# Reordering the batches of every second tile in a DLRM interaction kernel, and moving first-layer products, one-hots and one layer-2 product with them

## The chip, the cores and the metric

One Trainium2 chip, one core of it. The metric is the device time of one execution in microseconds, the median of several. Before the change it is 418.92 us (3 runs, 417.96 to 420.29). All times below are of the kernel before.

## What is computed

A recommendation tower over 2048 samples. Per sample, 26 rows of 128 numbers are looked up in 26 tables (one of 125,000 rows, the others of 12,500, 1,250 or 1,000), all pairwise dot products among the 26 rows and the dense feature vector are formed, and three dense layers follow:

```python
e = stack([tbl_0[ids[:, 0]], ..., tbl_25[ids[:, 25]]], axis=1)      # 2048 x 26 x 128
sd = einsum('bfd,bd->bf', e, dense)                                 # 26 products with the dense row
ss = einsum('bfd,bgd->bfg', e, e)                                   # upper triangle: 325 products
z = concatenate([dense, sd, pairs(ss), dense], axis=1)              # 607 numbers
h = maximum(z @ W_top1 + b_top1, 0)                                 # 512
h = maximum(h @ W_top2 + b_top2, 0)                                 # 256
y = h @ W_top3                                                      # 1
```

## The kernel before, in words

The 2048 samples are 16 tiles of 128. Two tiles make a pair k: the even tile 2k (u=0) and the odd one 2k+1 (u=1). Pairs 0 and 7 are unrolled, pairs 1 to 6 are a loop; each engine runs its own program of the same shape (`over_pairs`, L218).

For one tile the rows of all features must stand transposed in `feats[u]`. They come in two ways. **Cold** features (19, in five groups of `COLD_GROUPS`, L14: 4, 4, 4, 4 and 3) are gathered row by row: GpSimd issues one indirect DMA per feature and tile (L323), TensorE transposes them (`transposes`, L588, records at L594). **Hot** features (7, in `HOT_PAIRS`, L13: 2, 2, 2 and 1) come from small tables held in SBUF: VectorE writes one-hot columns (`make_onehot`, L362, records at L381), one instruction for each chunk of 125 table rows (8, 8, 8 and 10 chunks), and TensorE multiplies table by one-hots (`onehot_products`, L571, records at L583; 32, 32, 32 and 20 matmuls). One hot batch serves both tiles of its pair. Two one-hot buffers are used in turn: that of hot batch i is written only once the products of hot batch i-2 are done.

So TensorE works through 14 **batches** a pair, each into one of two PSUM banks `tp0` and `tp1`, in turn. `BATCHES` (L87) sets the order: hot 0, cold 0, hot 1, cold 1, hot 2, cold 2, hot 3, cold 3, cold 4 for the even tile, then cold 0 to 4 of the odd one. The place in that list, odd or even, names the bank (`bank_and_turn`, L96). A batch starts only when ScalarE has copied the batch before it in the same bank out to `feats` (`bank_free`, L566; ScalarE: `empty_cold`, `empty_hot`, L496 to 508, records at L494). ScalarE takes the batches in the same order. Before a tile's batches it also copies the last dot products of the tile before (`copy_grams`) and the dense rows (`place_dense`, L517).

After its batches a tile has four **gram** steps (`gram_half`, L606, records at L613): 16 matmuls each into PSUM `gp0` or `gp1`; VectorE (L345) and ScalarE (L494) copy one half of each step's result to `dots`. Gram step h waits for the copies of step h-2. The first gram step also waits until the last two batches of the tile have been copied to `feats` (`gram_wait`, L598). SyncE then packs `dots` into `z[u]` with 11 DMAs (`pack`, L292).

The dense layers run two tiles behind. Layer 1 of tile t-2 is four chunks of 8 matmuls (`layer1_chunk`, L622, records at L623 and L625), placed behind batches of tile t: behind the cold batches 0, 1, 2 and 4 (`LAYER1_AFTER`, L109), in the last tile behind 0, 1, 2 and 2. ScalarE applies the bias and ReLU (`relu1`, L510), layer 2 (`layer2`, L639, at L635, 16 matmuls) follows gram step 0, layer 3 gram step 2. In the last tile layer 2 of tile 13 stands between cold batches 2 and 3 (L673), with `relu1` on ScalarE at the same place (L546).

VectorE's program for a pair (L464): one-hots 2 and 3 of pair k; stage the row numbers of tile 2k+2 behind the even tile's last cold batch (`next_rows`, L410); gram copies of the even tile, with `relu2` inside; one-hots 0 and 1 of pair k+1; stage the numbers of tile 2k+3; gram copies of the odd tile. SyncE reloads the broadcast row numbers of the hot features (912 KB) once all four one-hot batches of a pair are written, then packs the even and the odd tile.

Of the kernel before, what the change touches and what calls it, by code (L numbers as in the profile page):

```python
# [44 lines left out]
def build(nc, io):  # L45
# [18 lines left out]
    hot = [f for pair in HOT_PAIRS for f in pair]  # L64
# [4 lines left out]
    HOT, NH, NC = len(hot), len(HOT_PAIRS), len(COLD_GROUPS)  # L69
# [3 lines left out]
    chunks = [chunks_of[pair[0]] for pair in HOT_PAIRS]  # L73
# [10 lines left out]

    BATCHES = []  # L87
    for i in range(NC):
        if i < NH:
            BATCHES.append(("hot", i))  # L90
        BATCHES.append((0, i))
    BATCHES += [(1, i) for i in range(NC)]
    EACH = len(BATCHES) // 2
    assert len(BATCHES) % 2 == 0

    def bank_and_turn(k, kind, i):  # L96
        n = BATCHES.index((kind, i))
        return n % 2, EACH * k + n // 2
# [7 lines left out]
    pieces, zrows = pair_pieces(NF)  # L106
    ZC = len(zrows)
    assert ZC == -(-PAIRS // P)
    LAYER1_AFTER = (0, 1, 2, 4)  # L109
    LAYER1_AFTER_LAST = (0, 1, 2, 2)  # L110

    QUEUES = ("sp", "act", "pool")
# [15 lines left out]
    with ctx:  # L128
# [98 lines left out]
        def there(t):  # L227

            return not isinstance(t, int) or 0 <= t < TILES
# [126 lines left out]
        def _(dve):  # L356
# [2 lines left out]
            def stage_rows(u, t):  # L359
                copy(idx[u][:, :], ids[:, bass.ds(t * FIELDS, FIELDS)]).then_inc(idx_staged, 1)  # L360

            def make_onehot(k, i):  # L362

                v, turn = slot_and_turn(k, i)

                found = hot_ids[0:K, ids_at[i]:ids_at[i + 1]].rearrange("k (r n) -> k r n", r=ROWS)
                found = found[:, :, :wide[i] // ROWS]
                if isinstance(k, int) and k == 0:
                    if i == 0:
                        dve.wait_ge(first_hot_ids_loaded, 16)  # L370
                    else:
                        dve.wait_ge(hot_ids_loaded, 16)
                elif i == 0:
                    dve.wait_ge(hot_ids_loaded, 16 * (k + 1))
                if not isinstance(turn, int) or turn > 0:

                    b, before = bank_and_turn(k, "hot", i - 2) if i > 1 else bank_and_turn(k - 1, "hot", NH - 2 + i)
                    dve.wait_ge(tp_ready[b], before + 1)
                for c in range(chunks[i]):
                    to = onehot[v][:, c * wide[i]:(c + 1) * wide[i]].rearrange("k (r n) -> k r n", r=ROWS)  # L380
                    made = dve.tensor_scalar(to, found, row_of32[0:K, c:c + 1], None, ALU.is_equal)  # L381
                made.then_inc(onehot_ready[v], 1)

            dve.sem_inc(gram_copied_dve, 2)
            dve.wait_ge(first_ids_loaded, 16)
# [31 lines left out]
            def copy_grams(u, t):  # L417
                for h in range(HALVES):

                    dve.wait_ge(gram_ready, HALVES * t + h + 1)  # L420
                    copy_gram(copy, u, h, (0, 1)).then_inc(gram_copied_dve, 1)
                    if h == 0 and there(t - 2) and there(t + 1):
                        relu2(t - 2)
                if not there(t + 1):
                    relu2(t - 2)
# [7 lines left out]
            def next_ids_and_tiles(k):  # L433
                next_rows(0, k)
                copy_grams(0, 2 * k)
                if there(2 * k + 2):
                    for i in range(2):
                        make_onehot(k + 1, i)
                next_rows(1, k)
                copy_grams(1, 2 * k + 1)  # L440

            def pair0(k):
                for s in range(2):
# [44 lines left out]
        @block.scalar  # L488
        def _(act):
            act.sem_inc(gram_copied_act, 2)  # L490
            act.wait_ge(setup_done, 4)

            def copy(dst, src):
                return act.activation(dst, src, ACT.Copy)  # L494

            def empty_cold(k, u, i):  # L496
                b, turn = bank_and_turn(k, u, i)
                act.wait_ge(tp_ready[b], turn + 1)
                copy_features(copy, u, tp[b][:, :].rearrange("d (f b) -> d f b", b=P), COLD_GROUPS[i]) \
                    .then_inc(tp_copied[b], 1)  # L500

            def empty_hot(k, i):
                b, turn = bank_and_turn(k, "hot", i)
                act.wait_ge(tp_ready[b], turn + 1)
                for u in range(2):
                    last = copy_features(copy, u, tp[b][:, :].rearrange("d (f u b) -> d u f b", u=2, b=P)[:, u],
                                         HOT_PAIRS[i])
                last.then_inc(tp_copied[b], 1)

            def relu1(t):  # L510

                act.wait_ge(h1_ready, t + 1)
                for c in range(C1):
                    act.activation(h1[:, c * P:(c + 1) * P], h1p[:, c * P:(c + 1) * P], ACT.Relu,  # L514
                                   bias=b1[:, c:c + 1]).then_inc(h1_relu, 1)

            def place_dense(u, t):  # L517

                copy(feats[u][:, 0:(P - 1) * PAD + 1:PAD], dense[:, bass.ds(t * P, P)]).then_inc(dense_placed, 1)

            def copy_grams(u, t):
                for h in range(HALVES):

                    act.wait_ge(gram_ready, HALVES * t + h + 1)
                    copy_gram(copy, u, h, (2, 3)).then_inc(gram_copied_act, 1)

            def split_step(s):

                act.wait_ge(table_loaded[s], 16 * 2)
                copy(table_of(parts[0], s), staged[s]).then_inc(rounded, 1)  # L530

            def pair(k):
                for u in range(2):
                    t = 2 * k + u
                    if isinstance(t, int) and t == 0:
                        for s in range(6):
                            split_step(s)
                        act.wait_ge(dense_loaded, 16)
                    place_dense(u, t)
                    for i in range(NC):  # L540
                        if u == 0 and i < NH:
                            empty_hot(k, i)
                            if isinstance(k, int) and k == 0 and i == 0:
                                for s in range(6, HOT):
                                    split_step(s)
                        if i == NC - 2 and not there(t + 1):  # L546
                            relu1(t - 2)
                        empty_cold(k, u, i)
                    if there(t - 2) and there(t + 1):
                        relu1(t - 2)  # L550
                    copy_grams(u, t)

            def weights_here():
                act.wait_ge(weights_loaded, 16 * len(weight_loads))

            over_pairs(act, pair, None, weights_here)
            pack_last(act, "act")

            for c in range(0, C1, 2):
                act.wait_ge(last_h1_ready, c + 1)  # L560
                act.activation(h1[:, c * P:(c + 1) * P], last_h1p(c), ACT.Relu, bias=b1[:, c:c + 1]) \
                   .then_inc(h1_relu, 1)

        @block.tensor
        def _(pe):
# [32 lines left out]
            def gram_wait(u, k, t):  # L598

                pe.wait_ge(dense_placed, t + 1)  # L600

                for i in (NC - 2, NC - 1):
                    b, turn = bank_and_turn(k, u, i)
                    pe.wait_ge(tp_copied[b], turn + 1)

            def gram_half(u, t, h):  # L606
# [59 lines left out]
            def pair(k):  # L666
                for u in range(2):
                    t = 2 * k + u
                    behind = there(t - 2)
                    for i in range(NC):  # L670
                        if u == 0 and i < NH:
                            onehot_products(k, i)
                        if i == NC - 2 and not there(t + 1):  # L673

                            layer2(t - 2)
                        transposes(k, u, i)
                        if i == 0 and behind:
                            layer1_wait(u, k - 1)
                        for c in range(C1):
                            if behind and (LAYER1_AFTER if there(t + 1) else LAYER1_AFTER_LAST)[c] == i:  # L680
                                last = layer1_chunk(u, t - 2, c, h1p[:, c * P:(c + 1) * P])
                                if c == C1 - 1:
                                    last.then_inc(h1_ready, 1)
                    gram_wait(u, k, t)
                    for h in range(HALVES):
                        gram_half(u, t, h)
                        if behind and there(t + 1):

                            if h == 0:
                                layer2(t - 2)  # L690
                            if h == 2:
                                layer3(t - 2)
# [97 lines left out]
```

## Time and profile before

| what | value |
|---|---|
| median of 3 runs | 418.92 us |
| the profiled execution's own time | 419.3 us |
| span of its trace | 417.5 us |
| TensorE busy, matmul | 365.6 us, 88% |
| TensorE busy, weight load | 354.6 us, 85% |
| VectorE busy | 266.7 us, 64% |
| ScalarE busy | 208.5 us, 50% |
| GpSimd busy | 294.9 us, 71% |
| mean granted TensorE clock | 0.975 |
| chain that ended last | TensorE 58%, VectorE 19%, GpSimd 9%, issue 8%, ScalarE 3% |

Engine names in the profile: PE is TensorE's matmul side, PEld its weight load, DVE VectorE, ACT ScalarE, POOL GpSimd, SP SyncE. A line of a timeline gives the start, the time from the first start to the last end of merged neighbours, the engine, the line of the kernel, operation, output and input, the count, and in brackets the idle time of that engine just before and what ended it. Matmuls are pipelined, so one batch's last end lies about 0.2 us behind the start of the next batch.

### The profile page before, as it was taken

How to read it: one execution, taken by the hardware profiler on the slowest of the kernel's cores; microseconds unless marked ns; L12 is line 12 of the kernel's file. 1: busy time of each engine (PE TensorE's matmuls, PEld its weight loads, DVE VectorE, ACT ScalarE, POOL GpSimd, SP SyncE). 2: the span in 40 equal slices, each digit the busy share in tenths (PEclk: the TensorE clock that was granted, in tenths of full speed). 3: DMA queues.
4: the chain of work that ended last, by engine and by line, in shares of the span. 5: the costliest groups of instructions: out<-in, count | busy, mean ns of one | idle time of the engine just before them, and what ended most of it. 6: DMA issues, size and time to landing. Idle time of an engine off the chain costs nothing.

```text
span 417.5 us, 8249 instructions
## 1 busy us (share of the span) xinstructions
PE 365.6 (88%) x3058; PEld 354.6 (85%) x3058; DVE 266.7 (64%) x497; ACT 208.5 (50%) x386; POOL 294.9 (71%) x314
## 2 busy tenths in 40 slices
PE   0658837999999998999999998999999998999797
PEld 0657737999889998999889988999889988989696
DVE  5984546935968289735967289735967289725063
ACT  2254645255743584455643583455643583455540
POOL 5877777777777777777777777777777777777110
PEclk9969968899999999999999999999999999999999
DMA  7996122242223322241223322242223322221100
GB/s 201 278 311 206 52 72 58 68 143 55 70 60 68 138 65 60 68 146 51 69 61 82 122 68 58 68 147 51 69 64 99 103 69 57 70 57 52 39 14 7
DMA packets 21248, 37.51 MB, mean 90 GB/s; under 512 B 7465, under 2 KB 13575, under 8 KB 21234
## 3 DMA queue, kind: packets, MB, share of 16 engines
q0 software_dynamic: 9824, 19.97, 17.9%
q1 hardware_dynamic: 11236, 17.29, 13.6%
q8 instruction: 9, 0.15, 0.2%
q10 hardware_dynamic: 174, 0.07, 0.1%
q14 instruction: 5, 0.04, 0.0%
HBM read 34.21 MB, written 0.01 MB: 82 GB/s over the span
## 4 chain that ended last, share of the span: by engine, by line
PE 58%; DVE 19%; POOL 9%; issue 8%; ACT 3%; DMA 1%; DVEq 0%; POOLq 0%
PE tp L583 24%; PE gp L613 19%; DVE onehot L381 14%; POOL rows L323 9%; PE h1p L625 5%; PE h2p L635 4%; DVE dots L345 3%; PE tp L594 3%; ACT feats L494 3%; PE h1p L623 2%; DMA rows<-in_tbl,idx 1%; DVE h L400 1%; PE gp L716 1%; DVE h2w L404 0%; DMA ids_all<-in_ids 0%
## 5 line engine op out<-in xcount | busy, mean ns | idle before, releaser
L323 POOL DMA_INDIRECT rows<-in_tbl,idx x304 | 292.4, 962 | 94.5 <-issue 90.9
L381 DVE TENSOR_SCALAR onehot<-hot_ids,row_of 125x516 fp32r<-125x516 int32 (+1 forms) x272 | 159.3, 659 | 17.8 <-PE tp L583 15.7
L494 ACT ACTIVATE feats<-tp 128x256 f32<-128x256 f32 (+2 forms) x176 | 103.2, 728 | 91.5 <-PE tp L583 80.4
L583 PE MATMUL tp<-onehot,table_part 125*128 125x256 f32 x928 | 123.6, 293 | 22.9 <-DVE table_part L430 19.2
L583 PEld LDWEIGHTS tp<-onehot,table_part 125*128 125x128 f32 x928 | 117.4, 198 | 24.4 <-issue 23.7
L613 PE MATMUL gp<-feats 128*123 128x104 f32 x1024 | 122.1, 275 | 15.9 <-ACT feats L494 9.1
L613 PEld LDWEIGHTS gp<-feats 128*123 128x123 f32 x1024 | 116.0, 191 | 20.3 <-issue 13.3
L494 ACT ACTIVATE dots<-gp 27x208 f32<-27x208 f32 x128 | 76.4, 597 | 85.5 <-PE gp L613 84.7
L345 DVE COPY dots<-gp 27x208 f32<-27x208 f32 x128 | 74.1, 579 | 68.5 <-PE gp L613 67.1
L594 PE MATMUL tp<-ident,rows 128*128 128x128 f32 x304 | 47.0, 277 | 9.0 <-ACT feats L494 4.3
L625 PE MATMUL h1p<-z,w1z 126*128 126x128 f32 x360 | 50.0, 274 | 0.0
L594 PEld LDWEIGHTS tp<-ident,rows 128*128 128x128 f32 x304 | 34.5, 142 | 13.6 <-issue 5.7
L625 PEld LDWEIGHTS h1p<-z,w1z 126*128 126x128 f32 x360 | 45.0, 191 | 0.0
L360 DVE COPY idx<-ids_all 128x26 int32 (+1 forms) x16 | 3.3, 205 | 49.2 <-PE tp L594 46.7
L635 PE MATMUL h2p<-h,w 128*128 128x128 f32 x248 | 30.8, 277 | 1.6 <-ACT h L514 1.2
L635 PEld LDWEIGHTS h2p<-h,w 128*128 128x128 f32 x248 | 29.0, 192 | 1.8 <-ACT h L514 1.4
L623 PE MATMUL h1p<-dense,w1d 128*128 (+1 forms) x120 | 23.2, 275 | 0.0
L623 PEld LDWEIGHTS h1p<-dense,w1d 128*128 128x128 f32 x120 | 18.1, 191 | 0.0
L514 ACT ACTIVATE h<-h1p,vectors 128x128 f32<-128x128 f32 x56 | 15.8, 370 | 0.8 <-PE h1p L625 0.7
L400 DVE TENSOR_SCALAR h<-h2p,vectors 128x128 f32<-128x128 f32 x30 | 9.2, 347 | 7.0 <-PE h2p L635 6.8
L259 POOL DMA_DIRECT2D z<-dots x3 | 1.8, 611 | 16.3 <-ACT dots L494 16.3
L494 ACT ACTIVATE feats<-dense 128x128 f32 (+1 forms) x16 | 7.2, 452 | 0.2
(38 smaller groups left out, 53.9 us busy)
## 6 DMA issues: line engine op xcount, KB each, us to landing
hot_ids<-in_hot_ids SPq DMA_DIRECT2D x7, 912.0 KB
rows<-in_tbl,idx POOLq DMA_INDIRECT x304, 2.5
rows<-in_tbl SPq DMA_DIRECT2D x2, 448.0 KB
dots<-in_tbl SPq DMA_DIRECT2D x2, 448.0 KB
w1z<-in_W_pairs SPq DMA_DIRECT2D x1, 768.0 KB, 9.5
hot_ids<-in_hot_ids SPq DMA_DIRECT2D x1, 652.5 KB
dense<-in_dense_by_tile SPq DMA_DIRECT2D x1, 640.0 KB, 4.0
z<-dots SPq DMA_DIRECT2D x16, 39.0 KB
```

The source lines that it names most:

```text
L323: pool.indirect_dma_start(rows[u][:, row_at[f] * D:(row_at[f] + 1) * D], None, io[f"tbl_{f - 1}"][:, :], bass.IndirectOffsetOnAxis(idx[u][ ...
L345: last = copy(dst[:, h * HALF:(h + 1) * HALF, :, j], src[j * PAD:j * PAD + NF, :, j * (NF - 1):(j + 1) * (NF - 1)])
L381: made = dve.tensor_scalar(to, found, row_of32[0:K, c:c + 1], None, ALU.is_equal)
L400: dve.tensor_scalar(h2[:, c * P:(c + 1) * P], h2p[:, c * P:(c + 1) * P], b2[:, c:c + 1], 0.0, ALU.add, ALU.max).then_inc(h2_relu, 1)
L494: return act.activation(dst, src, ACT.Copy)
L514: act.activation(h1[:, c * P:(c + 1) * P], h1p[:, c * P:(c + 1) * P], ACT.Relu, bias=b1[:, c:c + 1]).then_inc(h1_relu, 1)
L583: last = pe.matmul(tp[b][:, m * 2 * P:(m + 1) * 2 * P], part[:, rows_at:rows_at + D], onehot[v][:, hots:hots + 2 * P], start=c == 0 and n ...
L594: last = pe.transpose(tp[b][:, m * P:(m + 1) * P], rows[u][:, row_at[f] * D:(row_at[f] + 1) * D], ident[:, :])
L613: last = pe.matmul(gp[h % 2][0:P - PAD + NF, c * P:c * P + PER * (NF - 1)], feats[u][:, b * PAD:(b + PER - 1) * PAD + NF], batch[:, b:b + ...
L623: pe.matmul(out, w1d[:, c * P:(c + 1) * P], dense[:, bass.ds(t * P, P)], start=True, stop=False)
L625: last = pe.matmul(out, w1z[0:zrows[q], q * N1 + c * P:q * N1 + (c + 1) * P], z[u][0:zrows[q], q * P:(q + 1) * P], start=False, stop=q == ...
L635: last = pe.matmul(out, w2[:, q * N2 + c * P:q * N2 + (c + 1) * P], h1[:, q * P:(q + 1) * P], start=q == 0, stop=q == C1 - 1)
```

## The change

The even tile's order becomes cold 0, cold 1, hot 0, cold 2, hot 1, cold 3, hot 2, cold 4, hot 3; the odd tile's stays. Layer-1 chunks now go by the place n in a tile's list: in the even tile behind n = 1, 3, 8, 8 (behind cold 1, cold 2, and two behind hot 3), in the odd tile behind cold 1, 2, 3 and 4. The wait for the packed products goes along to the first chunk. One-hot 1 of the next pair is written in two steps, three chunks before the odd tile's gram copies and five behind them. In the last tile layer 2 of tile 13 is issued behind all five cold batches. In the first tile ScalarE splits four tables before the first batches and two more behind cold 1.

```diff
-    BATCHES = []
-    for i in range(NC):
-        if i < NH:
-            BATCHES.append(("hot", i))
-        BATCHES.append((0, i))
-    BATCHES += [(1, i) for i in range(NC)]
+    OF_EVEN = [(0, 0)]
+    for i in range(NH):
+        OF_EVEN += [(0, i + 1), ("hot", i)]
+    assert NC == NH + 1
+    OF_TILE = OF_EVEN, [(1, i) for i in range(NC)]
+    BATCHES = OF_TILE[0] + OF_TILE[1]
...
-    LAYER1_AFTER = (0, 1, 2, 4)
+    LAYER1_AFTER = (1, 3, 8, 8), (1, 2, 3, 4)
     LAYER1_AFTER_LAST = (0, 1, 2, 2)
...
-            def make_onehot(k, i):
+            def make_onehot(k, i, first=0, end=None):
...
-                for c in range(chunks[i]):
+                end = chunks[i] if end is None else end
+                for c in range(first, end):
...
-                made.then_inc(onehot_ready[v], 1)
+                if end == chunks[i]:
+                    made.then_inc(onehot_ready[v], 1)
...
                 copy_grams(0, 2 * k)
                 if there(2 * k + 2):
-                    for i in range(2):
-                        make_onehot(k + 1, i)
+                    make_onehot(k + 1, 0)
+                    make_onehot(k + 1, 1, 0, 3)
                 next_rows(1, k)
                 copy_grams(1, 2 * k + 1)
+                if there(2 * k + 2):
+                    make_onehot(k + 1, 1, 3)
...
-                        for s in range(6):
+                        for s in range(4):
                             split_step(s)
...
-                    for i in range(NC):
-                        if u == 0 and i < NH:
+                    for kind, i in OF_TILE[u]:
+                        if kind == "hot":
                             empty_hot(k, i)
...
                         empty_cold(k, u, i)
+                        if isinstance(t, int) and t == 0 and i == 1:
+                            for s in range(4, 6):
+                                split_step(s)
...
-                for i in (NC - 2, NC - 1):
-                    b, turn = bank_and_turn(k, u, i)
+                for kind, i in OF_TILE[u][-2:]:
+                    b, turn = bank_and_turn(k, kind, i)
                     pe.wait_ge(tp_copied[b], turn + 1)
...
-                    for i in range(NC):
-                        if u == 0 and i < NH:
+                    after = LAYER1_AFTER[u] if there(t + 1) else LAYER1_AFTER_LAST
+                    for n, (kind, i) in enumerate(OF_TILE[u]):
+                        if kind == "hot":
                             onehot_products(k, i)
-                        if i == NC - 2 and not there(t + 1):
-
-                            layer2(t - 2)
-                        transposes(k, u, i)
-                        if i == 0 and behind:
+                        else:
+                            transposes(k, u, i)
+                        if n == after[0] and behind:
                             layer1_wait(u, k - 1)
                         for c in range(C1):
-                            if behind and (LAYER1_AFTER if there(t + 1) else LAYER1_AFTER_LAST)[c] == i:
+                            if behind and after[c] == n:
                                 last = layer1_chunk(u, t - 2, c, h1p[:, c * P:(c + 1) * P])
                                 if c == C1 - 1:
                                     last.then_inc(h1_ready, 1)
+                    if not there(t + 1):
+                        layer2(t - 2)
                     gram_wait(u, k, t)
```

## Rows read from the trace of the kernel before

**Rows 1.** Timeline of TensorE, even tile of pair 4, batches to the first gram step

```profile
214.06 4.02 PE L583 MATMUL tp<-onehot,table_part 125*128 125x256 f32 x32
217.91 0.60 PE L594 MATMUL tp<-ident,rows 128*128 128x128 f32 x4
218.35 0.39 PE L623 MATMUL h1p<-dense,w1d 128*128 x2
...
219.26 4.07 PE L583 MATMUL tp<-onehot,table_part 125*128 125x256 f32 x32
...
229.67 2.65 PE L583 MATMUL tp<-onehot,table_part 125*128 125x256 f32 x20
...
234.76 1.94 PE L613 MATMUL gp<-feats 128*123 128x104 f32 x16 [0.31 <-ACT feats L494]
```

**Rows 2.** Timeline of TensorE, odd tile of pair 4, up to pair 5's first batch

```profile
243.71 0.60 PE L594 MATMUL tp<-ident,rows 128*128 128x128 f32 x4
...
246.66 0.63 PE L594 MATMUL tp<-ident,rows 128*128 128x128 f32 x4
...
248.01 1.06 PE L594 MATMUL tp<-ident,rows 128*128 128x128 f32 x7
...
250.75 1.94 PE L613 MATMUL gp<-feats 128*123 128x104 f32 x16 [0.78 <-ACT feats L494]
...
256.91 1.97 PE L613 MATMUL gp<-feats 128*123 128x104 f32 x16 [0.72 <-DVE dots L345]
...
261.06 4.02 PE L583 MATMUL tp<-onehot,table_part 125*128 125x256 f32 x32
```

**Rows 3.** Timeline of TensorE, pair 0 (no layer 1 there) and pair 1's first batch

```profile
33.31 4.03 PE L583 MATMUL tp<-onehot,table_part 125*128 125x256 f32 x32 [0.74 <-issue]
...
38.50 2.60 PE L583 MATMUL tp<-onehot,table_part 125*128 125x256 f32 x20 [0.72 <-issue]
...
50.40 1.04 PE L594 MATMUL tp<-ident,rows 128*128 128x128 f32 x8
53.28 0.63 PE L594 MATMUL tp<-ident,rows 128*128 128x128 f32 x4 [1.84 <-ACT feats L494]
...
58.70 0.90 PE L594 MATMUL tp<-ident,rows 128*128 128x128 f32 x3 [3.89 <-DMA rows<-in_tbl,idx]
...
72.25 5.49 PE L583 MATMUL tp<-onehot,table_part 125*128 125x256 f32 x32 [2.30 <-DVE w1d L461]
```

**Rows 4.** Timeline of ScalarE in pair 4: dense rows, and the odd tile's copies

```profile
215.65 0.44 ACT L494 ACTIVATE feats<-dense 128x128 f32 x1
...
245.43 2.98 ACT L494 ACTIVATE feats<-tp 128x512 f32<-128x512 f32 x3
248.65 1.74 ACT L494 ACTIVATE feats<-tp 128x256 f32<-128x256 f32 x4 [0.24 <-issue]
```

**Rows 5.** Timeline of VectorE in pair 4

```profile
218.11 9.31 DVE L381 TENSOR_SCALAR onehot<-hot_ids,row_of 125x516 fp32r<-125x516 int32 x18 [2.53 <-PE tp L583]
...
244.95 10.58 DVE L381 TENSOR_SCALAR onehot<-hot_ids,row_of 125x516 fp32r<-125x516 int32 x16
...
255.85 1.01 DVE L345 COPY dots<-gp 27x208 f32<-27x208 f32 x2
```

**Rows 6.** GpSimd: groups of instructions in 165.27 to 353 us, and the last gather

```profile
L323 POOL DMA_INDIRECT rows<-in_tbl,idx x151 | 142.9, 946 | 46.0 <-issue 44.8 <-DVE idx L360 1.2
...
387.46 0.95 POOL L323 DMA_INDIRECT rows<-in_tbl,idx  x1 [0.30 <-issue]
```

**Rows 7.** The page's DMA issues: count, KB, median us to landing

```profile
rows<-in_tbl,idx POOLq DMA_INDIRECT x304, 2.5
```

**Rows 8.** Timeline of TensorE in the last tile

```profile
389.11 0.83 PE L625 MATMUL h1p<-z,w1z 126*128 126x128 f32 x6
391.18 2.05 PE L635 MATMUL h2p<-h,w 128*128 128x128 f32 x16 [1.23 <-ACT h L514]
...
395.58 7.10 PE L613 MATMUL gp<-feats 128*123 128x104 f32 x64 [1.59 <-ACT feats L494]
```

More of the change, by code:

```diff
@@ L545, in pair @@
                                     split_step(s)
+                            continue
                         if i == NC - 2 and not there(t + 1):
```

## The prediction

> **What bounds the kernel now.** I read the page's table of busy time first: TensorE leads by far, and the chain that ended last runs mostly through it. Its times are sums over stages, so I then read TensorE's timeline over one pair of tiles from the loop. There every gap is seen with what ended it, and the distance between two starts is what a stage costs.
>
> The even tile of pair 4 goes from 214.06 to its first gram step at 234.76, in 20.70 us [rows 1]. Its grams end where the odd tile begins, at 243.71 [rows 2], 8.95 later. The odd tile's batches take 7.04, to 250.75, and its grams 10.31, to 261.06. A pair is 47.0 us. The odd tile's grams run 1.36 us over the even tile's. VectorE writes 16 one-hot chunks from 244.95 to 255.53 and only then copies gram results, at 255.85 [rows 5], five microseconds behind the first gram step, so gram step 2 starts only at 256.91, behind a gap that VectorE ended [rows 2].
>
> Second, I looked for what the PSUM banks cost. Hot 0 starts at 214.06, cold 0 at 217.91, the layer-1 chunk at 218.35, hot 1 at 219.26 [rows 1]: the products take 3.85, a cold batch 0.44, a chunk 0.91, together 5.20. Pair 0 has no layer 1, yet its two hot batches at 33.31 and 38.50 are 5.19 apart, with idle gaps of 0.74 and 0.72 in front of them [rows 3]. Hot batches share one bank, and ScalarE must have emptied it. So the distance from one hot batch to the next is 5.2 us with or without a chunk between them: today's chunks lie in a hole that the bank makes.
>
> Third, GpSimd. In the loop 151 gathers take 142.9 busy and 46.0 idle [rows 6], 1.25 us each, 47.5 us for a pair's 38, a little more than TensorE's pair. Gathers run ahead of TensorE by an amount that now shrinks by half a microsecond a pair, and the last is issued at 387.46 and lands 2.5 later [rows 6, 7].
>
> **The change part by part.** Let T be the time at which the even tile's batches may begin (214.06 in pair 4).
>
> *Start of the even tile.* Cold 0, cold 1 and a chunk take 0.44 + 0.44 + 0.91 = 1.8 us. Then hot 0 wants the bank of cold 0, which ScalarE empties only after the last gram copies and the dense rows. Odd tiles already begin so: third batch 2.88 behind the first in pair 0 [rows 3], 2.95 in pair 4 with a chunk between [rows 2]. ScalarE is some 0.2 later in an even tile, since the dense copy starts at 215.65 there [rows 4], 1.6 behind T, and at about 1.2 in an odd tile. I take 3.2 for T to hot 0, bounds 2.9 and 3.4. Before, hot 0 was at T.
>
> *Hot 0 to hot 3.* Between hot 0 and hot 1 lie cold 2 and a chunk, as before: 5.2. Between hot 1 and hot 2 only cold 3, between hot 2 and hot 3 only cold 4: still 5.2 each, now with holes of 0.9 and 1.0, as in pair 0 [rows 3]. Together 15.6, the same as before (229.67 less 214.06 is 15.61).
>
> *Hot 3 to the grams.* Hot 3 has 20 matmuls, 2.5 us (2.65 to its last end, less the 0.17 overlap). Behind it stand two chunks, 1.8. ScalarE's two small copies of hot 3 end under them, so the waits ahead of the grams, 0.31 of them at 234.76, go. ReLU, about 1.2, lies under gram step 0. That is 4.3 from hot 3 to the grams, against 5.09 now.
>
> Sum: 3.2 + 15.6 + 4.3 = 23.1 against 20.7, **+2.4 us per even tile**. The reason in one sentence: two chunks leave holes that stay open and are paid for again at the end, and the tile's start gets a wait of 1.4.
>
> Here a rule speaks against the change. The Trainium skill, Perfetto Trace Analysis, section Matmuls, wants independent groups to rotate through PSUM banks so that the copying out of one overlaps the matmuls of the next. The order here keeps the rotation, but leaves 0.44 us of cover for some 1.3 of emptying. By the rule alone, were rotation enough, the holes would cost nothing and the tile would be 1.9 shorter; pair 0 shows otherwise.
>
> *Odd tile, start.* The third batch starts at 2.95 as before, bound by ScalarE (three large copies, 245.43 to 248.41 [rows 4]). With its chunk moved behind it, cold 3 starts at 4.3, as now (248.01). Then comes a chunk, so cold 4 is at 5.6 and its last transpose ends at 6.15; the two copies of such a batch take 0.87 (half of 1.74 [rows 4]), and the gram step starts about 0.35 behind them as now: 7.35 against 7.04, **+0.3**.
>
> *Odd tile, grams.* VectorE writes 11 chunks in place of 16. At 0.66 each (10.58 by 16 [rows 5]) that is 7.3 us from 1.25 behind the tile's start, to 8.55; the row numbers add 0.3. Gram step 0 now ends at about 9.3, so all copies come on time and the grams take 8.95 as in the even tile: **-1.36**. The other five chunks, 3.3 us, follow the last gram copy and are done 4.9 behind T; hot 1 wants them at 8.4.
>
> *One-hots 2 and 3.* One-hot 2 can start only when hot 0's products are done, now at T + 7.2; its eight chunks take 5.3, so T + 12.5, and hot 2 wants it at T + 13.6. One-hot 3 starts at T + 12.5 too and takes 4.0 (9.31 less 5.3 [rows 5]), to T + 16.5, wanted at T + 18.8. Both are covered, the first by 1.1 only. If that cover goes, each microsecond is one per even tile.
>
> *Queues.* SyncE reloads the row numbers some 3 us later, with 17 us to go before the next one-hot. Its packs keep their place behind the gram copies; the wait for them now stands behind the second batch, later than before. GpSimd: cold batches of the even tile are wanted earlier, cold 1 by 9 us. The eighth gather of tile 14 is 30 before the last, 37.5 us, so issued at 349.9 and there at 352.4; T of pair 7 is about 354.9. That is 2.5 of cover at the worst place, and it grows when TensorE slows. Cost nothing.
>
> *Pair 0.* Its order and the table splits move, but tile 1's last cold batch waits 3.89 us for gathered rows at 58.70 [rows 3] and will still do so: nothing, with up to 3.9 us of slip hidden. **Pair 1** starts at a lowered clock (its hot 0 takes 5.49 in place of 4.0 [rows 3]), at which cold 0, cold 1 and the chunk fill the wait of 1.4 by themselves: +1.0 there, bounds 0 and 2.4.
>
> *Last tile.* Layer 2 of tile 13 waits 1.23 us for its ReLU, from the chunks' end to 391.18, and the last two batches and their copies come only behind it, grams at 395.58 [rows 8]. Now those batches run in the 1.2 us; their rows land at 389.96, in time. ScalarE copies them after the ReLU, under layer 2, which ends at 393.0; grams at about 393.15: **-2.4**. What follows shifts with it: tile 14's packs were issued nine microseconds before layer 1 wants them.
>
> Sum: pair 1 +1.0; six even tiles at +2.4, +14.4; six odd tiles at 0.3 - 1.36, -6.3; the end -2.4. Total **+6.7 us**. Against the profiled execution's 419.3 that is 426.0; the median of the runs is 0.4 lower, so I predict **425.6**.
>
> **Rivals.** (a) *The holes are filled and it is faster.* Were the bank free as soon as TensorE asks, an even tile would be 19.7 long, 1.0 under today's, and with -6.3 and -2.4 the sum is near -15. But gathers end it there: cold 4 of tile 15 can't start before 389.96, its copies and the gram step follow at about 391.3 against 395.58, so at most -4.3, about 414.6. It decides where an even tile loses less than 1.2 us. For it speaks that ScalarE is half idle and copies as soon as it can; against it the 5.19 of pair 0 and the 2.95 of odd tiles. Chance 0.05.
>
> (b) *Loss and gain cancel.* The even tile loses 1.2, give or take 0.3, because the start costs less than 3.2: the result lies within 2.1 us, at 419. Chance 0.07.
>
> (c) *VectorE becomes the bound.* If gram copies in the odd tile stay late, or one-hot 2 misses its cover by half a microsecond, either the 1.36 isn't regained (+8.2) or each even tile takes 0.5 more (+3.5). Together up to 437; the likelier single misses give 429 to 434. For it speaks the cover of 1.1; against it that both sums come from steady rows. Chance 0.13.
>
> (d) *Part of the change doesn't do what it says*: the end gains nothing, because tile 15's rows or copies hold it. Then 428, inside my range.
>
> **How the numbers follow.** The forecast has 0.75, and with its unknowns (T to hot 0 by 0.3 over seven tiles, pair 1 by 1.2, the end by 1) it spans 422 to 429. I let the range go from 421.5 to 430, which leaves out (a), (b) and the far part of (c), some 0.18. About 0.5%, 2.1 us, is what a measurement of this kernel can tell from no change. Faster 0.05, same 0.07, slower 0.88.
>
> **What would show it.** In the loop of the changed trace: third batch of the even tile 3.2 behind the first, with a gap ended by ScalarE; hot batches 5.2 apart, with gaps of about 0.7 by the record before hot 2 and hot 3; first gram step 23.1 behind the first batch; no gap ended by VectorE in odd grams, 8.95 long; a pair of 48.4 us; grams of tile 15 two microseconds behind its last chunk plus layer 2. The forecast is wrong if hot batches come closer than 5.0, or if one-hots end gaps before hot 2.

## The result, and the profile after

The changed kernel takes 422.77 us in the median of ten runs, against 418.77 for the kernel before in ten runs. One of the changed kernel's ten took 554.49 us at a mean granted clock of 0.67 and is left out of the ratio. The ratio is 1.0087, with a 95% interval of 1.0063 to 1.0111: slower by 0.9%, or 3.6 us (the two medians lie 4.0 apart). The profiled execution took 420.95, with a span of 419.1. It is the fastest of the changed kernel's runs, 1.8 under its median, while that of before (419.3) was near its median. So the two traces are only 1.65 apart, and a reader must not expect them to add up to 3.6.

The part of the timeline of TensorE in the changed kernel that answers to [rows 1], the even tile of pair 4, to its first gram step (columns as before: start, length, engine, line, operation, count, idle time ahead and what ended it):

```profile
212.88 1.04 PE L604 MATMUL tp<-ident,rows 128*128 128x128 f32 x8
213.75 0.39 PE L633 MATMUL h1p<-dense,w1d 128*128 x2
...
215.93 4.02 PE L593 MATMUL tp<-onehot,table_part 125*128 125x256 f32 x32 [1.12 <-ACT feats L500]
219.79 0.60 PE L604 MATMUL tp<-ident,rows 128*128 128x128 f32 x4
220.22 0.39 PE L633 MATMUL h1p<-dense,w1d 128*128 x2
...
221.13 4.03 PE L593 MATMUL tp<-onehot,table_part 125*128 125x256 f32 x32
225.00 0.60 PE L604 MATMUL tp<-ident,rows 128*128 128x128 f32 x4
226.31 4.01 PE L593 MATMUL tp<-onehot,table_part 125*128 125x256 f32 x32 [0.70 <-ACT feats L500]
230.15 0.49 PE L604 MATMUL tp<-ident,rows 128*128 128x128 f32 x3
231.43 2.63 PE L593 MATMUL tp<-onehot,table_part 125*128 125x256 f32 x20 [0.79 <-ACT feats L500]
...
235.68 1.87 PE L623 MATMUL gp<-feats 128*123 128x104 f32 x16
```

Three idle gaps are new, each ended by ScalarE's copy out of the bank: 1.12 before hot 0, 0.70 before hot 2, 0.79 before hot 3. Hot 0 starts 3.05 behind the first batch. The hot batches are 5.20, 5.18 and 5.12 apart, whether a chunk stands between them (the first distance) or not (the other two). The gap ahead of the grams is gone. First batch to grams is 22.80, where it was 20.70.

What hot 0 waits for is on ScalarE's timeline:

```profile
213.08 1.27 ACT L500 ACTIVATE dots<-gp 27x208 f32<-27x208 f32 x2 [0.69 <-PE gp L623]
214.38 0.43 ACT L500 ACTIVATE feats<-dense 128x128 f32 x1
214.83 2.01 ACT L500 ACTIVATE feats<-tp 128x512 f32<-128x512 f32 x2
```

The last gram copies of the tile before and the dense rows keep ScalarE until 214.81. Only then does it copy cold 0, about one of the 2.01 us, and hot 0 starts at 215.93.

The odd tile, and pair 5's first batch, which answer to [rows 2]:

```profile
244.56 1.04 PE L604 MATMUL tp<-ident,rows 128*128 128x128 f32 x8
...
247.48 0.63 PE L604 MATMUL tp<-ident,rows 128*128 128x128 f32 x4 [0.99 <-ACT feats L500]
...
251.90 1.94 PE L623 MATMUL gp<-feats 128*123 128x104 f32 x16 [0.34 <-ACT feats L500]
...
260.84 1.04 PE L604 MATMUL tp<-ident,rows 128*128 128x128 f32 x8
```

Batches to grams take 7.34 (7.04 before), the grams 8.94 (10.31 before), with no gap that VectorE ends. VectorE's timeline says why, against [rows 5]:

```profile
245.81 7.29 DVE L384 TENSOR_SCALAR onehot<-hot_ids,row_of 125x516 fp32r<-125x516 int32 x11
253.03 0.16 DVE L362 COPY idx<-ids_all 128x26 int32 x1
253.87 1.25 DVE L347 COPY dots<-gp 27x208 f32<-27x208 f32 x2 [0.69 <-PE gp L623]
```

Eleven chunks end at 253.10, and now VectorE waits 0.69 for the gram step, not the other way about. One-hots 2 and 3 come in time:

```profile
219.99 9.31 DVE L384 TENSOR_SCALAR onehot<-hot_ids,row_of 125x516 fp32r<-125x516 int32 x18 [2.24 <-issue]
```

They begin 7.1 behind the tile's start, as worked out, and no gap of TensorE in the loop is ended by them. The last tile, against [rows 8]:

```profile
393.34 0.83 PE L635 MATMUL h1p<-z,w1z 126*128 126x128 f32 x6
394.01 0.93 PE L604 MATMUL tp<-ident,rows 128*128 128x128 f32 x7
395.40 2.05 PE L645 MATMUL h2p<-h,w 128*128 128x128 f32 x16 [0.47 <-ACT h L520]
397.29 7.03 PE L623 MATMUL gp<-feats 128*123 128x104 f32 x64
```

The last seven transposes now run in layer 2's wait, and the grams start 8.45 behind the tile's first batch (388.84) in place of 10.94 (384.64 to 395.58).

Added up over the two traces, in us:

| term | forecast | measured in the two traces |
|---|---|---|
| even tile, first batch to grams, pairs 2 to 7 | 6 x 2.4 = +14.4 | +13.1 (2.15 in pairs 2 to 6, 2.32 in the last) |
| the same, pair 1 | +1.0 | -0.6 |
| odd tile, first batch to grams, pairs 1 to 6 | 6 x 0.3 = +1.8 | +1.8 |
| odd tile's grams, pairs 1 to 6 | 6 x 1.36 = -8.2 | -7.5 |
| even tile's grams, seven | 0 | -0.5 |
| last tile, first batch to grams, and what follows | -2.4 | -2.5 |
| start of pair 1 | 0 | -2.1 (72.25 to 70.15) |
| sum | +6.7 | +1.65 |

### The profile page after: what moved, and what is told of

The parts are those of the page before. It is cut to its first block, busy times and chain, and to the rows that moved or that the text cites. A ratio compares the mean times of both kernels' runs of the same rounds, so it can differ in the third digit from the quotient of the medians.

```text
span 419.1 us, 8248 instructions
## 1 busy us (share of the span) xinstructions
PE 357.8 (85%) x3058; PEld 347.9 (83%) x3058; DVE 270.7 (65%) x497; ACT 215.7 (51%) x386; POOL 294.6 (70%) x314
## 4 chain that ended last, share of the span: by engine, by line
PE 72%; ACT 10%; POOL 9%; issue 6%; DMA 1%; DVE 1%; ACTq 0%; POOLq 0%
PE gp L623 26%; PE tp L593 24%; POOL rows L325 9%; ACT feats L500 8%; PE h1p L635 7%; PE h2p L645 7%; PE tp L604 3%; PE h1p L633 2%; ACT dots L500 2%; PE gp L727 1%; DMA rows<-in_tbl,idx 1%; PE h2p L658 0%; DMA ids_all<-in_ids 0%; DVE dots L347 0%; ACT h L520 0%
## 5 line engine op out<-in xcount | busy, mean ns | idle before, releaser
L500 ACT ACTIVATE feats<-tp 128x256 f32<-128x256 f32 (+2 forms) x176 | 106.0, 729 | 100.2 <-PE tp L593 87.0
L347 DVE COPY dots<-gp 27x208 f32<-27x208 f32 x128 | 78.0, 609 | 97.0 <-PE gp L623 95.5
L593 PE MATMUL tp<-onehot,table_part 125*128 125x256 f32 x928 | 118.5, 285 | 19.0 <-ACT feats L500 17.4
L593 PEld LDWEIGHTS tp<-onehot,table_part 125*128 125x128 f32 x928 | 112.2, 190 | 24.3 <-ACT feats L500 18.3
L623 PE MATMUL gp<-feats 128*123 128x104 f32 x1024 | 119.4, 273 | 4.0 <-issue 2.6
L500 ACT ACTIVATE dots<-gp 27x208 f32<-27x208 f32 x128 | 79.9, 624 | 68.0 <-PE gp L623 66.1
L604 PE MATMUL tp<-ident,rows 128*128 128x128 f32 x304 | 45.7, 280 | 35.1 <-DMA rows<-in_tbl,idx 24.6
```

What stands on the lines that cost most here:

```text
L347: last = copy(dst[:, h * HALF:(h + 1) * HALF, :, j], src[j * PAD:j * PAD + NF, :, j * (NF - 1):(j + 1) * (NF - 1)])
L593: last = pe.matmul(tp[b][:, m * 2 * P:(m + 1) * 2 * P], part[:, rows_at:rows_at + D], onehot[v][:, hots:hots + 2 * P], start=c == 0 and n ...
L604: last = pe.transpose(tp[b][:, m * P:(m + 1) * P], rows[u][:, row_at[f] * D:(row_at[f] + 1) * D], ident[:, :])
L623: last = pe.matmul(gp[h % 2][0:P - PAD + NF, c * P:c * P + PER * (NF - 1)], feats[u][:, b * PAD:(b + PER - 1) * PAD + NF], batch[:, b:b + ...
```

## The experiments

All were timed beside the kernel before on the same chip, whose median lay between 418.81 and 419.18. Diffs are against the kernel named, and lines left out of them are marked by dots.

| kernel | median us | ratio to before, 95% interval |
|---|---|---|
| order_only | 430.98 | 1.0277, 1.025 to 1.0304 |
| split_only | 417.69 | 0.9978, 0.9958 to 0.9997 |
| tail_only | 416.86 | 0.9938, 0.9915 to 0.9961 |
| split_tail | 418.15 | 0.9971, 0.9949 to 0.9994 |
| fewer_gathers | 408.89 | 0.9741, 0.9707 to 0.9774 |
| chunks_1358 | 419.07 | 1.0009, 0.9995 to 1.0023 |
| half_copy | 416.62 | 0.9938, 0.9922 to 0.9953 |
| splits_first | 423.91 | 1.0116, 1.0097 to 1.0136 |
| tail_pad40 | 416.88 | 0.9946, 0.9923 to 0.9969 |
| after_pad6 | 423.08 | 1.0125, 1.0091 to 1.016 |
| split_tail_0123 | 416.36 | 0.9948, 0.9926 to 0.9969 |

**order_only**: the new order with its chunks, and nothing else. Against the changed kernel:

```diff
-                    make_onehot(k + 1, 0)
-                    make_onehot(k + 1, 1, 0, 3)
+                    for i in range(2):
+                        make_onehot(k + 1, i)
...
-                if there(2 * k + 2):
-                    make_onehot(k + 1, 1, 3)
...
+                            if i == NC - 2 and not there(t + 1):
+                                layer2(t - 2)
                             transposes(k, u, i)
...
-                    if not there(t + 1):
-                        layer2(t - 2)
```

> The change without its one-hots in two steps and without the move of layer 2 in the last tile: the new order of batches with the new places of the layer-1 chunks alone. My theory: an even tile 2.1 us longer, an odd tile's start 0.3, an odd tile's grams again 10.3 with VectorE's gap: a pair of about 49.3 us, and 7 x 2.1 + 6 x 0.3 less the 1 to 4 us that pair 1 gained = 12 to 15 us over the kernel before, about 431 to 434. Rival: VectorE's delay hides behind the longer odd start, and it is about 426.

It came out 12.2 over the kernel before (430.98 less 418.81), at the low edge of what my theory gave, and well over the rival's 426. The even tiles take 22.8 from first batch to grams, as in the changed kernel. The odd tile's grams:

```profile
256.15 1.94 PE L621 MATMUL gp<-feats 128*123 128x104 f32 x16 [0.34 <-ACT feats L498]
...
261.83 1.97 PE L621 MATMUL gp<-feats 128*123 128x104 f32 x16 [0.23 <-DVE dots L347]
...
266.04 1.04 PE L602 MATMUL tp<-ident,rows 128*128 128x128 f32 x8
```

They take 9.89, not 10.3. The rival had a part of it: the odd tile's longer start hides 0.3 of VectorE's delay. Behind this order the one-hots in two steps are therefore worth 0.95 a pair, 5.7 in all, and with 2.5 from the last tile that is the 8.2 between the medians of this kernel and the changed one.

**chunks_1358**: the third layer-1 chunk back into the hole behind cold 3.

```diff
-    LAYER1_AFTER = (1, 3, 8, 8), (1, 2, 3, 4)
+    LAYER1_AFTER = (1, 3, 5, 8), (1, 2, 3, 4)
```

> The changed kernel with one number different: in the even tile the third layer-1 chunk stands behind cold 3 (between hot 1 and hot 2) in place of at the end. My theory: hot 1 to hot 2 stays at 5.2 us, since the chunk runs in the bank's hole, and the even tile ends 0.9 earlier, 21.9 in place of 22.8: 7 x 0.9 = 6.3 us less, though the gathers take up to 2 of it: 416.5 to 418.5. Rival: the distance is set by products and batches themselves, so the chunk only moves and the time stays at 422.8.

```profile
221.84 4.06 PE L593 MATMUL tp<-onehot,table_part 125*128 125x256 f32 x32
225.73 0.60 PE L604 MATMUL tp<-ident,rows 128*128 128x128 f32 x4
226.17 0.39 PE L633 MATMUL h1p<-dense,w1d 128*128 x2
226.40 0.83 PE L635 MATMUL h1p<-z,w1z 126*128 126x128 f32 x6
227.07 4.02 PE L593 MATMUL tp<-onehot,table_part 125*128 125x256 f32 x32
...
232.21 2.64 PE L593 MATMUL tp<-onehot,table_part 125*128 125x256 f32 x20 [0.79 <-ACT feats L500]
```

Hot 1 to hot 2 is 5.23 with the chunk in it and 5.18 without: the chunk is free there. The even tile takes 22.18 in place of 22.83, 0.65 less and not 0.9: one chunk behind hot 3 no longer covers the whole copying of it. The time is 3.7 under the changed kernel's, a little above my bracket. The rival is out.

**half_copy**: the changed kernel without ScalarE's second copy of every hot batch.

```diff
-                for u in range(2):
+                for u in range(1):
                     last = copy_features(copy, u, tp[b][:, :].rearrange("d (f u b) -> d u f b", u=2, b=P)[:, u],
```

> The changed kernel, which leaves out ScalarE's second copy of each hot batch (the odd tile's half), 0.44 us. VectorE clears that tile once at the start, for 3 to 4 us. My theory: hot 1 to hot 2 and hot 2 to hot 3 fall from about 5.15 to 4.7, hot 0 to hot 1 stays at 5.20 since a chunk fills it, the even tile is 0.9 shorter: about 417 to 419. Rival: hot 2 and hot 3 wait for their one-hots or for the record of the products, and the distances stay.

```profile
221.03 4.02 PE L593 MATMUL tp<-onehot,table_part 125*128 125x256 f32 x32
...
225.74 4.01 PE L593 MATMUL tp<-onehot,table_part 125*128 125x256 f32 x32 [0.26 <-ACT feats L500]
...
230.45 2.63 PE L593 MATMUL tp<-onehot,table_part 125*128 125x256 f32 x20 [0.36 <-ACT feats L500]
```

The two open distances fell to 4.71 and 4.71, from 5.18 and 5.12; hot 0 to hot 1 (215.90 to 221.03) only to 5.13. A shorter emptying shortens the gaps that had no chunk in them. This shows the cause of the two holes: it is ScalarE's copy of the hot batch that the next hot batch waits for. The wait of 1.1 before hot 0 has no run of its own. It stays as it was here (hot 0 starts 3.03 behind the first batch), and its cause is read from ScalarE's timeline above.

**split_only**, against the kernel before: the one-hots in two steps and nothing else.

```diff
...
-                    for i in range(2):
-                        make_onehot(k + 1, i)
+                    make_onehot(k + 1, 0)
+                    make_onehot(k + 1, 1, 0, 3)
                 next_rows(1, k)
                 copy_grams(1, 2 * k + 1)
+                if there(2 * k + 2):
+                    make_onehot(k + 1, 1, 3)
```

> The kernel before with one part of the change: one-hot 1 of the next pair in two steps, three chunks before and five behind the odd tile's gram copies. My theory: in the loop the odd tile's grams take 8.95 us in place of 10.31 and no gap there is ended by VectorE. But TensorE then outruns the gathers (47.5 us a pair), so the odd tile's last cold batch waits for rows from about pair 3 on, and of 6 x 1.36 = 8.2 us only some 1.5 to 3 arrive: about 416.5 to 417.5. Rival: gathers have cover enough, and all 8.2 us arrive, about 410.5. Rival: VectorE only moves its delay to the next even tile (five chunks ahead of one-hots 2 and 3), no change.

The waits of TensorE from 72 us on, in total, number and longest:

```profile
PE tp L598 <- DMA rows<-in_tbl,idx: 6.2, 4, 2.3
```

VectorE's wait on the gram copies is gone and odd grams take 8.9, but a wait for gathered rows has taken its place, 6.2 us. In pair 4 the odd grams take 10.5, at half the clock from 249.2 to 252.7. Of some 7.5 us, 1.1 arrived.

**tail_only**, against the kernel before: layer 2 of tile 13 behind the last batches.

```diff
-                        if i == NC - 2 and not there(t + 1):
-
-                            layer2(t - 2)
                         transposes(k, u, i)
...
+                    if not there(t + 1):
+                        layer2(t - 2)
                     gram_wait(u, k, t)
```

> The kernel before with layer 2 of tile 13 behind all five cold batches of the last tile. My theory: grams of tile 15 start about 8.5 us behind the tile's first batch in place of 10.94, everything behind them shifts with it, -2.4 us, 416.4. Rival: the copies of the last two batches stand behind the ReLU on ScalarE and the grams wait for them as before: no change.

Its last tile goes from first batch to grams in 8.45, and the ratio is worth 2.6 us (the medians lie 2.0 apart). As expected.

**split_tail**: both of these together.

> The kernel before with both the one-hots in two steps and the last tile's layer 2 moved, without the new order of batches. My theory: the parts that gain, without the part that costs; the last cold batch of tile 15 can't start before its rows at about 390.0, so grams there at about 391.5 in place of 395.6: -4, about 414.8, some 8 us under the changed kernel. Rival: the order itself was the gain, and this stays at or above the changed kernel's 422.8.

This expectation missed by over three microseconds: 418.15, and no better than tail_only. Tile 13 in this kernel:

```profile
340.77 0.60 PE L598 MATMUL tp<-ident,rows 128*128 128x128 f32 x4
343.58 0.55 PE L598 MATMUL tp<-ident,rows 128*128 128x128 f32 x3 [2.21 <-DMA rows<-in_tbl,idx]
...
345.36 3.51 PE L617 MATMUL gp<-feats 128*123 128x104 f32 x16 [0.33 <-ACT feats L498]
```

The stretches around it, with the granted clock in the column behind the engines' busy times:

```profile
341.00:345.00 4.00, 1.78 (x15) 1.38 (x13) 4.00 (x8) 2.05 (x5) 3.08 (x4) 1.00 0.29 72
345.30:348.70 3.40, 3.34 (x16) 3.37 (x17) 0.00 (x0) 0.91 (x4) 2.48 (x4) 0.51 0.22 56
348.70:352.00 3.30, 3.30 (x33) 3.30 (x31) 2.47 (x6) 1.26 (x2) 2.61 (x3) 1.00 0.23 60
```

TensorE reaches the last cold batch before its rows and idles for 2.2 us. Behind it a gram step runs at 0.51 of the clock (1.2 of 2.4 GHz) and takes 3.51 us where it takes 1.94. So reaching the gathers' limit can cost more than the wait. It doesn't do so each time: split_only waits 2.28 in pair 4 and 2.27 in pair 6 for the same batch, and only the first is followed by the low clock; here the wait of 1.80 in pair 3 isn't, those of 2.27 in pair 4 and 2.21 in pair 6 are. I had the limit and not its price.

**fewer_gathers**, against split_tail, leaves out two of the 19 gathers of every tile from pair 1 on:

```diff
...
                     for f in group:
+                        if later and f in (1, 5):
+                            continue
                         pool.indirect_dma_start(
...
```

> The kernel split_tail, which leaves out the gathers of features 1 and 5 in all pairs but the first (the old rows are used again), so 34 gathers a pair, 42.5 us. My theory: the gathers were the cap, so now all of it arrives: pairs of about 45.5 us, 6 x 1.36 + 2.4 = 10.6 us under the kernel before, about 408. Rival: the gathers were no cap, and the time is that of split_tail within 0.5 us.

408.89, 9.3 us under split_tail. No row wait is left in the loop, odd grams take 8.88 in every pair, and the last tile starts at 376.7 in place of 385.6. The gathers are the limit of the kernel once TensorE is sped up.

**splits_first**: against the changed kernel. The text on record says that it leaves out half_copy's copies too; the kernel that ran keeps them, so it is to be compared with the changed kernel.

```diff
-                        for s in range(4):
+                        for s in range(6):
                             split_step(s)
...
-                        if isinstance(t, int) and t == 0 and i == 1:
-                            for s in range(4, 6):
-                                split_step(s)
```

> The changed kernel, but half_copy's omission too, with ScalarE splitting six tables before the first batches as in the kernel before. My theory: hot 0 of pair 0 starts some 3 us later than in half_copy, and nothing of it arrives at pair 1, since tile 1's last cold batch waits for its rows at 57 to 59 us either way: the time of half_copy within 1 us. Rival: pair 0's new order is what brings pair 1 forward, from 72.25 to 70.15, and this one comes 2 us later.

Hot 0 of pair 0 starts at 25.41 in place of 22.89 and the first grams at 46.62 in place of 42.83. Tile 1's last batch then waits for no rows at all, and pair 1 starts at 71.68, 1.5 later than in the changed kernel's trace. My statement that nothing of a slip in pair 0 arrives is refuted in part: of 3.8 us, 2.3 was covered. (GpSimd issued tile 1's last gather 1.3 later here too, at 55.80 in place of 54.53, so the run doesn't tell the two apart.) The median is 1.1 over the changed kernel's, with intervals of the two ratios that overlap.

**tail_pad40** and **after_pad6**: where does the earlier start of pair 1 come from? Both add matmuls that nobody reads, at the start:

```diff
             pe.wait_ge(setup_done, 4)
+            for _ in range(40):
+                pe.matmul(gp[0][:, 0:1], ident[:, :], ident[:, 0:1], start=True, stop=True)
```

> The kernel tail_only (old order, last tile changed) with 40 extra matmuls of one column on TensorE at the very start, where it waits anyway. They shift its code by 80 instructions. In all five traces with the old order an instruction DMA of 0.02 MB lies at 56 to 57 us, while TensorE waits for tile 1's last cold batch (it starts at 58.1 to 58.8 there, 3.3 to 4.0 behind the issue of its last gather); with the new order it lies at 60 to 65, under the grams, and the batch starts at 56.8 to 57.2. My theory: the fetch of code in that wait costs 1.5 us, and which instruction it falls on is what the new order changed. So here the batch starts at about 57.2, pair 1 at about 70.8 in place of 72.4, and the time is 1 to 1.5 us under tail_only, 415.5. Rival: the gathered rows themselves land later with the old order, and nothing changes.

> The changed kernel with 6 such matmuls at the start, so its code lies 12 instructions later. My theory: the fetch now falls on tile 1's cold batches as in the old order, the last of them starts at about 58.5 in place of 57.2, pair 1 at about 72, and the time is 1 to 1.5 us over the changed kernel, about 424. Rival: the place of the code doesn't matter, 422.8.

The times that my theory gave didn't come: the medians stayed (416.88 against 416.86; 423.08 against 422.77), and in tail_pad40 the batch started at 59.06, not at 57.2. But a second thing moved with the fetch, and the traces tell them apart. Take when GpSimd issues the last gather of tile 1, and how long behind that the batch starts. In tail_only:

```profile
54.71 0.94 POOL L323 DMA_INDIRECT rows<-in_tbl,idx  x1 [0.31 <-issue]
58.70 0.90 PE L594 MATMUL tp<-ident,rows 128*128 128x128 f32 x3 [3.69 <-DMA rows<-in_tbl,idx]
```

and in tail_pad40:

```profile
56.53 0.94 POOL L323 DMA_INDIRECT rows<-in_tbl,idx  x1 [0.30 <-issue]
59.06 0.90 PE L594 MATMUL tp<-ident,rows 128*128 128x128 f32 x3 [3.05 <-DMA rows<-in_tbl,idx]
```

In tail_only the fetch of instructions, 16 KB, runs from 56.7 to 57.6, and the batch starts 3.99 behind the issue. In tail_pad40 the fetch lies at 45 to 46, and the batch starts 2.53 behind it. That is the 1.5 us of the theory. It doesn't show in the start, since the gather was issued 1.82 later: two gathers of the first 35 us took 2.0 us each where they take 0.95 to 1.35 in tail_only. Why they did isn't settled.

The queues say what the fetch does to the gather. These are tail_only from 56 to 57 us:

```profile
q0 software_dynamic: 30, 0.06, 23.0%
q8 instruction: 1, 0.02, 6.0%
```

A gather is 32 packets. Thirty of the last gather's fall into this stretch, beside the fetch, and the other two start at 57.6, when the fetch ends. In tail_pad40 all 32 start together at 58.2. In after_pad6 the fetch lies at 54.9 to 55.9, one packet comes late, and the batch starts 2.98 behind the issue, against 2.65 in the changed kernel; but the issue was 0.56 earlier.

Over all thirteen traces the batch starts 3.0 to 4.0 behind the issue in the five where packets of that gather fall beside a fetch, the kernel before among them (4.03), and 2.5 to 2.7 in the other eight, the changed kernel among them (in one of the eight, splits_first, it waits for no rows). So of the 1.5 us by which this batch starts earlier in the changed kernel (58.70 to 57.18), 1.4 is a fetch that no longer meets the gather. No run moves the fetch and nothing else, so this is read from the packets and not isolated.

**split_tail_0123**: the try at a version under both. Against split_tail, beside the 40 matmuls of tail_pad40:

```diff
...
-    LAYER1_AFTER = (0, 1, 2, 4)
+    LAYER1_AFTER = (0, 1, 2, 4), (0, 1, 2, 3)
...
```

> A try at a version under both kernels: split_tail with the fourth layer-1 chunk of odd tiles ahead of cold 4 in place of behind it, and 40 extra matmuls at the start. In split_tail the odd tile's last cold batch waited up to 2.3 us for gathered rows, and in pairs 4 and 6 the grams behind it ran at the low clock (16 matmuls in 3.2 and 3.5 us in place of 1.9). My theory: the chunk fills 0.9 of that wait, idle stretches stay short enough for the clock, the end is set by tile 15's last rows at about 391 to 392, and the time is about 415. Rival: the clock drops in any case, and it stays at split_tail's 418.

416.36, near neither figure. Most pairs are as hoped, but in pair 4 cold 4 still waits and the odd grams take 11.9 at the low clock. It is 6.4 us under the changed kernel and 0.5% under the kernel before; tail_only with one moved call has 0.6%, and the two can't be told apart.

## Why the prediction came out as it did

**Direction and mechanism held.** The even tile pays for open holes and for a wait at its start, more than the rest of the change returns. The first distance (hot 0 behind the start), the 5.2 between hot batches, the odd tile's 7.34, the 8.94 of its grams and the last tile's gain are all in the trace, and half_copy and chunks_1358 show the cause of the holes. The cause of the wait before hot 0 is read from the trace alone. The Trainium skill, Perfetto Trace Analysis, section Matmuls, asks for rotation through banks so that emptying overlaps the next group. The trace agrees only where the other bank's work is as long as the emptying: behind hot 1, 0.44 us of transposes stand against the 1.31 from their start (225.00), right behind the products, to the next hot batch (226.31), and a gap of 0.70 is left; behind hot 0 a chunk of 0.91 stands beside them, and there is none.

**Sizes were off; the sum was 6.7 where 3.6 was measured.** The steps:

The step "start of the even tile" took 3.2 and it was 3.05; the distance from hot 2 to hot 3 was 5.12 and not 5.2, and hot 3 to the grams 4.25 and not 4.3. Together 2.15 in place of 2.4, or 1.3 us over six tiles.

The step "odd tile, grams" took pair 4's 10.31, the second largest of six (10.12 to 10.33, mean 10.20). The gain was 1.26 and not 1.36: 0.6 us the other way. One pair stood for six where a mean was to be had.

The step "pair 1" was wrong in its reasoning. I let the low clock fill the wait for ScalarE. In the changed kernel's trace this wait isn't there at all:

```profile
70.15 1.10 PE L604 MATMUL tp<-ident,rows 128*128 128x128 f32 x8 [2.30 <-DVE w1d L467]
...
71.98 4.02 PE L593 MATMUL tp<-onehot,table_part 125*128 125x256 f32 x32
```

While TensorE waits 2.3 us for `w1d`, ScalarE finishes its gram copies and the dense rows (at 69.58), so it can copy cold 0 at once, and the bank is free in time. That trace also has no low clock there (hot 0 takes 4.02, against 5.49 [rows 3]), and the tile is 0.6 shorter than before. In order_only and splits_first the same eight transposes take 1.97, at the low clock, and the tile is 0.7 longer than before. Forecast +1.0; measured between -0.6 and +0.7.

The step "pair 0 costs nothing" took the wait of 3.89 for gathered rows as fixed. In the changed kernel it is 2.99, and pair 1 starts 2.1 earlier. This is the largest single miss. The batch behind that wait starts 1.5 earlier, 1.4 of it by the fetch of instructions that no longer falls beside the gather. The grams behind it, up to pair 1, take 11.01 in place of 11.60, and the stretch at half the clock in which they begin ends at 62.5 in place of 65.2. Over all traces pair 1 starts at 70.1 to 71.7 with the new order and at 71.8 to 73.1 with the old. None of this was foreseen.

What is left between 1.65 in the traces and 3.6 by the ratio belongs to executions that were not traced, and their mean granted clocks say what kind they were. Four of the changed kernel's executions, the traced one among them, had 0.992 and took 420.95 to 421.79; five had 0.984 or 0.988 and took 422.70 to 424.07. So the trace shows the kernel at its best clock, and the median lies where the clock was lower. A likely place for that is pair 1: order_only and splits_first, traced at a mean clock of 0.988, run at half the clock from about 70 or 71 us for 3.4 us, and their even tile is 1.3 longer there than in the changed kernel's trace at 0.992. Where the clock was low in the untraced executions is not shown.

The forecast of 425.6 was 2.8 over the median, within the stated range but near its lower end. In the two traces alone, 1.65 apart, the total would even have looked like rival (b), by a gain before the loop that neither the forecast nor (b) names. The direction was reasoned from the even tile; that the unforeseen gain at the start of pair 1 was too small to turn it was luck.

**Rivals.** (a) and (b) are out as mechanisms: the even tile loses 2.1, not less than 1.2 and not 1.2 give or take 0.3. (c) didn't come: one-hots 2 and 3 end no gap, and the gram copies are on time. (a)'s floor by the gathers, though, was the right limit for other kernels: split_only and split_tail ran into it, and a price in clock came on top.

## What to carry to other kernels

Before moving work away from between two users of one buffer, compare the distance with and without that work at a place where the trace has both. If the distance is the same, the work was free there, and it is paid for where it goes unless it covers another wait: here one chunk of 0.9 us moved back into its hole gave 0.65 a tile. When an engine is sped up, look at which supply has the next longest period for a round, here 47.5 us of gathers against 46.9 of TensorE. An engine that catches up with its supply idles in pieces that can also cost its clock. And when a run moves one thing, check in its trace that nothing else moved: two medians that stay the same can hide two effects that cancel.

## What was not expected of the hardware

A wait of 2.2 us for rows was followed by 3.4 us at a granted clock of 0.51, in which a step of 1.94 us took 3.51; repeated waits of 1.1 us and 0.7 us in the changed kernel's loop left the clock at full level. Of the four waits of 2.2 to 2.3 us in split_only and split_tail three were followed by the low clock and one wasn't, so the same wait was charged nearly twice or once.

A fetch of TensorE's instructions of 16 KB held back one or two of the 32 packets of a gather that met it, and the batch that waited for these rows started 0.3 to 1.5 us later behind the gather's issue than in traces where they didn't meet.
